# Projecting q and k ahead of v for the next batch, in a fused transformer layer

## The chip, the cores and the metric

The kernel runs on one core of one Trainium2 chip. The metric is the time of one execution on the device in microseconds (us). The core has five engines with a queue of instructions each, worked through in order: TensorE (PE in the profile), VectorE (DVE), ScalarE (ACT), GpSimd (POOL) and SyncE (SP), which here does nothing but wait and issue DMAs. ScalarE and GpSimd issue some DMAs too. Engines meet through semaphores only.

## The reference

For 32 batches of 512 tokens: embedding rows of 256 values, causal attention with 16 heads of 16 values and ALiBi, and a feed-forward with ternary weights, each behind a layer norm and with its residual.

```python
h = take(weight, x)                                  # 32 x 512 x 256
q, k, v = split(layernorm(h) @ W_attn.T)             # 16 heads of 16
s = q @ k.T / 4 + slope[head] * (j - i), causal
y = softmax(s) @ v
h = h + y @ W_proj.T
n = layernorm(h)
h = h + relu(n @ Wq1.T + b1) @ Wq2.T + b2            # Wq in {-1, 0, 1}
```

## The kernel before

The kernel is a pipeline over batches. Every engine runs the same loop, `iteration(t, par)` for t = -1 to 33 (all but the first and last passes in a hardware loop), and each pass has 40 slots. A slot holds one unit of attention for batch t (`st_unit`, line 826: transposed scores, then the exponential on ScalarE at line 505 and the causal mask on GpSimd at line 415), one unit of plain scores for finding row maxima (`s_unit`, line 849, then VectorE at line 583; it runs 17 slots ahead, so from slot 23 on it belongs to batch t+1), and pieces of other work that the tables of slots at lines 114 to 133 deal out: the weighted sums with v (`PV_SLOT`), the front part of batch t+1, the output projection of batch t-1 (`PROJ_SLOT`, slots 13 and 14) and the feed-forward of batch t-1 (from slot 20 on). There is no scheduler: the tables set the order in which each engine meets its pieces, and each engine goes through the 40 slots in turn. An engine that waits in one slot holds all that its program has behind it.

The front part of batch t+1 uses one PSUM bank, `front_bank`, in turn: two transposes of x (slots 0 and 2), two projections of v (`v_project`, line 894), four of q and k (`qk_project`, line 884: n = 0 is q of heads 0 to 7, 1 is k of these heads, 2 and 3 are those of heads 8 to 15), and two transposes of row maxima. `front_bank_free` makes TensorE wait until the use before has been read out.

A projection of v is read out by one copy on ScalarE (line 534). A projection of q or k is split into three bf16 parts: ScalarE copies the high part (line 485), VectorE takes the rest (line 643), ScalarE copies the middle part (line 528, one slot on), and GpSimd computes the low part (`qk_low`, line 421, one slot on). The parts lie in `parts[:, n % 2]`; so projection n + 2 can begin to fill it only when the spread of n has landed. A spread (`spread`, line 304, transfers at line 312) is six DMAs of 128 KB on SP's queue, which bring the parts into `q_aug` or `k_aug`, the operands of the scores. SP waits for `qk_lo` before it.

The row maxima of a group of four heads are transposed (line 993, `MAX_SLOT`), split on VectorE one slot on (lines 615 to 622) and brought into `q_aug` by three small DMAs that ScalarE issues two slots on (line 493). `st_unit` of the group waits for them: those of group 1, transposed in slot 5, are issued in slot 7 and wanted in slot 10; group 2 has slots 15, 17 and 20.

The weighted sums come with row sums. These take a way round: `y_raw` is copied into `yT` and `denom` (SP, lines 339 and 340, slots 2, 12, 22 and 32), VectorE takes reciprocals (line 628, slot 6 for the second half of batch t-1), SP writes them to DRAM (line 347, slot 7) and loads them back, spread over 128 rows, as `inv_denom` (line 355, slot 9), GpSimd multiplies `yT` by them (line 441, slot 11), and then the output projection (line 908, slots 13 and 14) can start. The copy of `y_raw` in slot 12 waits for the output projection of the batch before, since both use `yT`. SP also stores the result in slot 5 and loads `res` in slot 10.

The order within a slot of SP's program decides which of these goes first:

```python
if slot in SPREAD_SLOT and present(t + 1):
    spread(t + 1, 1 - par, SPREAD_SLOT[slot])        # line 328
if slot % 10 == Y_OUT_AT:                            # line 330
    ...
if slot in INV_OUT_SLOT:                             # line 341, {28: 0, 7: 1}
    ...
if slot - 2 in INV_OUT_SLOT:                         # line 349
    ...
```

In ScalarE's program a slot has the exponential, then the DMAs of maxima (`max_out`), then the copies of the front part.

Of the kernel before, what the change touches and what calls it, by code (L numbers as in the profile page):

```python
# [72 lines left out]
def present(b):  # L73
    return isinstance(b, Batch) or 0 <= b < NB


def upto(b, per, n):

    return b.times(per, n) if isinstance(b, Batch) else b * per + n


def wait(eng, sem, per, b, n):

    if present(b) and (isinstance(b, Batch) or b * per + n > 0):
        eng.wait_ge(sem, upto(b, per, n))
# [15 lines left out]
def st_blocks(n):  # L101
# [3 lines left out]
    if n < 8:  # L105
# [6 lines left out]


XT_SLOT = {0: 0, 2: 1}
V_SLOT = {4: 0, 6: 1}
QK_SLOT = {9: 0, 13: 1, 18: 2, 21: 3}
MAX_SLOT = {5: 1, 15: 2, 25: 3, 34: 4}
PV_SLOT = {6: 0, 0: 1, 2: 2}
PROJ_SLOT = {13: 0, 14: 1}
# [5 lines left out]
INV_SLOT = {27: 0, 6: 1}  # L125
INV_OUT_SLOT = {28: 0, 7: 1}
NORM_SLOT = {33: 0, 11: 1}
SPREAD_SLOT = {13: 0, 15: 1, 22: 2, 23: 3}
STAT2_LAG, NORM2_LAG = 1, 3
B2_SLOT = {20: 0, 23: 1}  # L130
OUT_ADD_SLOT = {32: 0, 3: 1}
# [8 lines left out]
OUT_BANK_GROUPS = (1, 2)  # L140
FRONT_USES = sorted([(s, "xt", n) for s, n in XT_SLOT.items()] + [(s, "qk", n) for s, n in QK_SLOT.items()]
                    + [(s, "v", n) for s, n in V_SLOT.items()]
                    + [(s, "max", n) for s, n in MAX_SLOT.items() if n not in OUT_BANK_GROUPS])
# [14 lines left out]
def block_program(nc, x, table, w_attn, w_proj, w1, b1, w2, b2, q_const, k_const, out):  # L158
    with ExitStack() as ctx:
# [137 lines left out]
        def _(sp):  # L297
            def load_ids(b):
                wait_alone(sp, emb_in, 64, b - 1, 64)
                with nc.allow_non_contiguous_dma(reason="2 KB of ids"):  # L300
                    src = x[bass.ds(row(b), 1), :].rearrange("o (j p) -> p (o j)", p=P)
                    sp.dma_start(ids[:], src).then_inc(ids_in, 16)

            def spread(b, par, n):

                aug, given = (q_aug, Q_PARTS) if n % 2 == 0 else (k_aug, K_PARTS)
                h0 = 8 * (n // 2)
                wait_alone(sp, qk_lo, 4, b, n + 1)
                wait_alone(sp, st_mm, 40, b - 2, 40)
                for k, part in enumerate(given):  # L310
                    dst = aug[ALIBI_ROWS + k:ALIBI_ROWS + PART_ROWS:TERMS, par, h0:h0 + 8, :]
                    sp.dma_start(dst.rearrange("p h t -> p (h t)"), parts[:, n % 2, part, :]).then_inc(aug_in[n], 16)  # L312

            def iteration(t, par):
                for slot in range(SLOTS):
# [10 lines left out]
                    if slot == 0 and present(t) and present(t + 2):  # L326
                        load_ids(t + 2)
                    if slot in SPREAD_SLOT and present(t + 1):
                        spread(t + 1, 1 - par, SPREAD_SLOT[slot])
                    if slot % 10 == Y_OUT_AT:  # L330
# [51 lines left out]
        def _(pool):  # L382
# [35 lines left out]
            def qk_low(b, n):  # L418
                pool.wait_ge(qk_mid, upto(b, 4, n + 1))
                wait(pool, aug_in[(n - 2) % 4], 96, b if n >= 2 else b - 1, 96)  # L420
                pool.tensor_tensor(parts[:, n % 2, 2, :], qk_rest[:], parts[:, n % 2, 1, :],  # L421
                                   ALU.subtract).then_inc(qk_lo, 1)
# [20 lines left out]
            def reciprocal_root(b, which, half):  # L443

                t0, t1 = (0, NT) if which == 0 else (2 * half, 2 * half + 2)
                wait_alone(pool, ln_step[which], 2 * NT, b, 2 * NT if which == 0 else 4 * half + 4)
                pool.tensor_scalar(rstd[:, which, t0:t1], mean_var[:, which, t0:t1, 1], EPS, None,
                                   ALU.add).then_inc(rstd_step[which], 1)
                pool.wait_ge(rstd_step[which], upto(b, 2 + 2 * which, 2 * half + 1))
                pool.tensor_tensor(rstd[:, which, t0:t1], rstd[:, which, t0:t1], neg_half[:, t0:t1],  # L450
                                   ALU.pow).then_inc(rstd_step[which], 1)

            def iteration(t, par):
                for slot in range(SLOTS):
# [10 lines left out]
                    if slot == max(LN1_STAT_SLOT) + 1 and present(t + 2):  # L465
                        reciprocal_root(t + 2, 0, 0)
                    if slot - 1 in QK_SLOT and present(t + 1):
                        qk_low(t + 1, QK_SLOT[slot - 1])
                    if slot in B2_SLOT and present(t - 1):
# [12 lines left out]
        def _(act):  # L482
            def split_high(dst, src, mm, done, per, b, n):
                wait(act, mm, per, b, n + 1)
                act.copy(dst, src).then_inc(done, 1)  # L485
# [21 lines left out]
            def iteration(t, par):  # L507
                for slot in range(SLOTS):
# [8 lines left out]
                    if slot in XT_SLOT and present(b):  # L517
                        n = XT_SLOT[slot]
                        wait(act, qk_mm, 4, b - 1, 4)
                        split_high(xT_hi[:, n, :], front_bank[:], xt_mm, xt_hi, 2, b, n)  # L520
                    if slot in QK_SLOT and present(b):
                        n = QK_SLOT[slot]
                        wait(act, aug_in[(n - 2) % 4], 96, b if n >= 2 else b - 1, 96)
                        split_high(parts[:, n % 2, 0, :], front_bank[:], qk_mm, qk_hi, 4, b, n)
                    if slot - 1 in QK_SLOT and present(b):
                        n = QK_SLOT[slot - 1]
                        act.wait_ge(qk_r, upto(b, 4, n + 1))
                        act.copy(parts[:, n % 2, 1, :], qk_rest[:]).then_inc(qk_mid, 1)  # L528
                    if slot in V_SLOT and present(b):
                        n = V_SLOT[slot]  # L530
                        act.wait_ge(v_mm, upto(b, 2, n + 1))
# [228 lines left out]
        def _(pe):  # L760
# [127 lines left out]
            def v_project(b, n):  # L888
                terms = [(w, xx, c) for c in range(CC)
                         for w, xx in ((wv_hi, xT_hi), (wv_hi, xT_lo), (wv_lo, xT_hi))]  # L890
                for j in range(2):
                    tok = slice(P * (2 * n + j), P * (2 * n + j) + P)
                    for i, (w, xx, c) in enumerate(terms):
                        ins = pe.matmul(front_bank[:, C * j:C * j + C], xx[:, c, tok], w[:, c, :], start=(i == 0),  # L894
                                        stop=(i == len(terms) - 1))
                ins.then_inc(v_mm, 1)
# [62 lines left out]
            def iteration(t, par):  # L959
                for slot in range(SLOTS):  # L960
# [10 lines left out]
                    b = t + 1  # L971
                    front = slot in XT_SLOT or slot in QK_SLOT or slot in V_SLOT
                    if front and present(b):
# [5 lines left out]
                        else:  # L979
                            v_project(b, V_SLOT[slot])  # L980
                    if slot in MAX_SLOT:
# [73 lines left out]
```

## Time and profile before

| what | value |
|---|---|
| time, median of 3 runs | 2251.43 us (2250.68 to 2258.94) |
| profiled execution: its own time | 2262.15 us |
| its span from first to last instruction | 2260.4 us |
| TensorE busy | 2031.3 us, 90% |
| VectorE busy | 1679.5 us, 74% |
| ScalarE busy | 1359.5 us, 60% |
| GpSimd busy | 1326.8 us, 59% |
| chain that ended last: share on TensorE | 73% |
| mean granted clock of TensorE | 0.962 |

Busy shares are means over the span. The time of the profiled execution is that of one run with the profiler on; it is compared with the median of the runs only through differences. In the rows of the trace a queue's name ends in q where an engine issues a DMA (SPq, ACTq); the time of such a row is that of issuing, not of the transfer.

### The profile page before, as it was taken

The page shows a single profiled execution, that of the slowest core. Times are in us where ns is not written, and L with a number is a line of the kernel's source. Part 1 is how long each engine was busy: PE and PEld are TensorE (multiplying, and loading weights), DVE is VectorE, ACT ScalarE, POOL GpSimd, SP SyncE. Part 2 cuts the span into 40 slices and gives each one's busy share as a digit, 9 for nine tenths or more (in the row PEclk, how much of TensorE's full clock was granted, in tenths as well). Part 3 has the DMA queues.
Part 4 walks back from the last instruction along what each step waited for, and adds up shares of the span by engine and source line. Part 5 has one row for each costly group of instructions (what it writes and reads, how often), then busy time and mean ns, then how long its engine had stood idle before and what let it go on. Part 6 is the DMA issues. An engine that isn't in the chain of part 4 may idle for free.

```text
span 2260.4 us, 60487 instructions
## 1 busy us (share of the span) xinstructions
PE 2031.3 (90%) x16562; PEld 1439.2 (64%) x16562; DVE 1679.5 (74%) x5864; ACT 1359.5 (60%) x2625; POOL 1326.8 (59%) x2187
## 2 busy tenths in 40 slices
PE   2789998999989999999989999999999999999986
PEld 2446666666666666666667666666666666666655
DVE  5578787877777787777777778777777778777751
ACT  0356665666666566666656666565666656666663
POOL 2246665556666565665656666565566655566553
PEclk6799999999999999999999999999999999999998
DMA  3233333223333223333322333332233332233310
GB/s 94 71 92 93 93 106 95 82 72 99 84 104 102 79 79 89 92 95 104 97 73 77 91 93 106 100 90 74 83 93 94 106 93 83 68 92 94 94 40 27
DMA packets 196073, 197.22 MB, mean 87 GB/s; under 512 B 49818, under 2 KB 170778, under 8 KB 195610
## 3 DMA queue, kind: packets, MB, share of 16 engines
q1 hardware_dynamic: 177236, 174.24, 26.9%
q0 software_dynamic: 6144, 16.79, 2.8%
q8 instruction: 156, 2.56, 0.5%
q10 hardware_dynamic: 12288, 1.60, 0.4%
q14 instruction: 249, 2.04, 0.3%
HBM read 37.85 MB, written 17.83 MB: 25 GB/s over the span
## 4 chain that ended last, share of the span: by engine, by line
PE 73%; DVE 6%; issue 6%; DMA 5%; SPq 3%; ACT 3%; ACTq 3%; POOL 1%; DVEq 0%; POOLq 0%
PE pv_bank L867 12%; PE st_bank L826 11%; PE ffn_bank L935 11%; PE acc_bank L955 10%; PE s_bank L849 10%; PE front_bank L884 6%; PE front_bank L894 4%; PE acc_bank L908 3%; ACTq L493 2%; DMA q_aug<-parts 2%; SPq L312 2%; PE ffn_bank L908 2%; PE front_bank L875 2%; DMA q_aug<-m_parts 2%; DVE s_bank L583 1%
## 5 line engine op out<-in xcount | busy, mean ns | idle before, releaser
L583 DVE CUSTOM_DVE_ANT_0 s_bank<-s_bank,mask 128x512 f32<-128x512 f32 (+3 forms) x2048 | 964.2, 510 | 240.3 <-PE s_bank L849 237.0
L505 ACT ACTIVATE prob<-st_bank 128x512 f32<-128x512 f32 x1280 | 737.0, 598 | 478.5 <-PE st_bank L826 323.6
L415 POOL TENSOR_SCALAR_AFFINE_SELECT prob<-prob 128x256 f32<-128x256 f32 (+1 forms) x1280 | 463.4, 371 | 637.1 <-ACT prob L505 629.6
L849 PE MATMUL s_bank<-k_aug,q_aug 102*128 102x512 bf16 (+3 forms) x2048 | 498.2, 305 | 69.9 <-DVE row_max L583 67.3
L826 PE MATMUL st_bank<-q_aug,k_aug 112*128 112x128 bf16 (+3 forms) x3584 | 512.1, 248 | 52.2 <-issue 22.0
L826 PEld LDWEIGHTS st_bank<-q_aug,k_aug 112*128 112x128 bf16 (+1 forms) x3584 | 243.2, 99 | 257.9 <-ACT prob L505 109.7
L428 POOL TENSOR_TENSOR h_lo<-h_full,h_hi 128x512 fp32r<-128x512 f32 x256 | 328.2, 1282 | 124.6 <-ACT h_hi L561 121.7
L867 PE MATMUL pv_bank<-prob,v_aug 128*32 128x512 f32 (+3 forms) x4096 | 358.4, 445 | 0.2 <-POOL prob L415 0.2
L935 PE MATMUL ffn_bank<-x2T_hi,w1T 128*128 128x256 f32 x1024 | 286.4, 312 | 37.8 <-ACT h_full L557 18.9
L583 DVE DVE_READ_ACCUMULATOR2_ANT row_max<- 128x1 f32 x2048 | 283.4, 138 | 0.7
L849 PEld LDWEIGHTS s_bank<-k_aug,q_aug 102*128 102x128 bf16 x2048 | 184.0, 99 | 130.4 <-DVE row_max L583 94.5
L935 PE MATMUL ffn_bank<-x2T_lo,w1T 128*128 128x256 f32 x1024 | 256.9, 283 | 0.0
L557 ACT ACTIVATE h_full<-ffn_bank,b_col 128x256 f32<-128x256 f32 x512 | 214.5, 473 | 62.8 <-PE ffn_bank L935 59.0
L935 PEld LDWEIGHTS ffn_bank<-x2T_hi,w1T 128*128 128x128 f32 x1024 | 195.3, 191 | 74.2 <-ACT h_full L557 29.4
L955 PE MATMUL acc_bank<-w2T,h_hi 128*128 128x256 f32 x1024 | 223.1, 300 | 2.0 <-POOL h_lo L428 2.0
L643 DVE TENSOR_TENSOR qk_rest<-front_bank,parts 128x512 f32<-128x512 f32 x128 | 88.5, 691 | 163.0 <-ACT parts L485 163.0
L955 PE MATMUL acc_bank<-w2T,h_lo 128*128 128x256 f32 x1024 | 205.2, 282 | 0.0
L935 PEld LDWEIGHTS ffn_bank<-x2T_lo,w1T 128*128 128x128 f32 x1024 | 196.5, 192 | 1.7
L867 PEld LDWEIGHTS pv_bank<-prob,v_aug 128*32 128x32 f32 x4096 | 94.3, 109 | 139.6 <-issue 116.6
L421 POOL TENSOR_TENSOR parts<-qk_rest,parts 128x512 bf16<-128x512 f32 x128 | 148.7, 1162 | 57.4 <-ACT parts L528 55.5
L955 PEld LDWEIGHTS acc_bank<-w2T,h_hi 128*128 128x128 f32 x1024 | 159.5, 191 | 34.7 <-POOL h_lo L428 28.2
L561 ACT CAST h_hi<-h_full 128x512 fp32r<-128x512 f32 x256 | 158.6, 619 | 10.2
(111 smaller groups left out, 2928.9 us busy)
## 6 DMA issues: line engine op xcount, KB each, us to landing
q_aug<-parts SPq DMA_DIRECT2D x384, 128.0 KB, 2.4
k_aug<-parts SPq DMA_DIRECT2D x384, 128.0 KB, 2.5
res<-emb SPq DMA_DIRECT2D x32, 512.0 KB, 4.7
yT<-y_raw SPq DMA_DIRECT2D x128, 128.0 KB
inv_denom<-inv_scratch SPq DMA_DIRECT2D x64, 256.0 KB
out<-res SPq DMA_DIRECT2D x32, 512.0 KB, 3.0
q_aug<-m_parts ACTq DMA_DIRECT2D x384, 4.0 KB, 1.8
emb<-table,ids POOLq DMA_INDIRECT x128
```

What stands on the lines that cost most here:

```text
L415: pool.affine_select(out=v, in_=v, compare_op=ALU.is_ge, fill=0.0, base=0, pattern=pat, channel_multiplier=-1).then_inc(zero_done, 1)
L421: pool.tensor_tensor(parts[:, n % 2, 2, :], qk_rest[:], parts[:, n % 2, 1, :], ALU.subtract).then_inc(qk_lo, 1)
L428: pool.tensor_tensor(h_lo[:, 2 * u:2 * u + 2, :], h_full[:, n % 2], h_hi[:, 2 * u:2 * u + 2, :], ALU.subtract).then_inc(f1_lo, 1)
L505: act.activation(prob[:, m, :], st_bank[n % 2][:], ACT.Exp).then_inc(exp_done, 1)
L557: act.activation(h_full[:, n % 2, i, :], ffn_bank[:, 256 * i:256 * i + 256], ACT.Relu, bias=b1_col[:, 2 * u + i:2 * u + i + 1]).then_inc(f ...
L561: act.copy(h_hi[:, 2 * u:2 * u + 2, :], h_full[:, n % 2]).then_inc(f1_hi, 1)
L583: ins = dve.tensor_tensor_reduce(bank_cols, bank_cols, mask[:, T - w:T], 1.0, MASKED, ALU.add, ALU.max, row_max[:, g % 2, GH * h + qb:GH * ...
L826: ins = pe.matmul(st_bank[n % 2][:, col + a - q0:col + z - q0], k_aug[0:rows, par, GH * g + h, q0:q0 + P], q_aug[0:rows, par, GH * g + h, ...
L849: ins = pe.matmul(s_bank[n % 2][:, col:col + w], q_aug[0:K_SCORES, bp, GH * g + h, qb * P:qb * P + P], k_aug[0:K_SCORES, bp, GH * g + h, 0 ...
L867: ins = pe.matmul(pv_bank[32 * h:32 * h + 32, q0:T], v_aug[:, par, kb, GH * g + h, :], prob[:, unit, col:col + T - q0], start=(kb == 0), s ...
L935: ins = pe.matmul(ffn_bank[:, 256 * i:256 * i + 256], w1T[:, c, P * f:P * f + P], xx[:, c, 256 * half:256 * half + 256], start=(k == 0), s ...
L955: ins = pe.matmul(acc_bank[:, C * j:C * j + C], hh[:, f, P * j:P * j + P], w2T[:, f, :], start=first, stop=last, skip_group_check=True)
```

## The change

Only tables change: q and k of heads 0 to 7 are projected in slots 4 and 7 in place of 9 and 13, v in slots 10 and 13 in place of 4 and 6, and the spreads of the four projections stand in slots 6, 9, 20 and 23 of SP's program in place of 13, 15, 22 and 23. All engines read the same tables, so the copies, remainders and low parts move with their projections.

```diff
 XT_SLOT = {0: 0, 2: 1}
-V_SLOT = {4: 0, 6: 1}
-QK_SLOT = {9: 0, 13: 1, 18: 2, 21: 3}
+QK_SLOT = {4: 0, 7: 1, 18: 2, 21: 3}
+V_SLOT = {10: 0, 13: 1}
@@
-SPREAD_SLOT = {13: 0, 15: 1, 22: 2, 23: 3}
+SPREAD_SLOT = {6: 0, 9: 1, 20: 2, 23: 3}
```

## Rows read from the trace of the kernel before

**Rows 1.** Waits of TensorE: total us, times, longest.

```profile
PE ffn_bank L935 <- DVE x2T_lo L677: 18.8, 19, 2.3
PE st_bank L826 <- DMA q_aug<-m_parts: 16.3, 14, 2.1
PE acc_bank L908 <- POOL yT L441: 12.2, 4, 9.8
```

**Rows 2.** Timeline of SP's queue, one pass: start, duration, instruction, tile, count.

```profile
1031.57 0.64 SPq L355 DMA_DIRECT2D inv_denom<-inv_scratch  x1
...
1047.46 4.40 SPq L312 DMA_DIRECT2D k_aug<-parts  x6
1055.08 3.77 SPq L312 DMA_DIRECT2D q_aug<-parts  x6
```

**Rows 3.** Timeline of TensorE, the same pass.

```profile
1023.50 0.47 PE L894 MATMUL front_bank<-wv_hi,xT_hi 128*128 128x256 f32 x1
...
1032.54 0.39 PE L826 MATMUL st_bank<-q_aug,k_aug 112*128 112x128 bf16 x2 [0.15 <-DMA q_aug<-m_parts]
...
1035.91 0.58 PE L884 MATMUL front_bank<-xT_hi,wqk_hi 128*128 128x512 f32 x1
...
1037.54 1.99 PE L908 MATMUL acc_bank<-wp,yT 128*128 128x256 f32 x8
```

**Rows 4.** The chain that ended last, in order of time, the same pass.

```profile
1030.71 1.71 DMA q_aug<-m_parts
...
1046.63 3.69 DMA q_aug<-parts
```

**Rows 5.** Timeline of ScalarE, same pass; in brackets the idle time before and its releaser.

```profile
1037.68 0.58 ACT L485 CAST parts<-front_bank 128x512 bf16<-128x512 f32 x1 [0.81 <-PE front_bank L884]
...
1045.61 1.90 ACTq L493 DMA_DIRECT2D q_aug<-m_parts  x3
...
1050.42 0.58 ACT L485 CAST parts<-front_bank 128x512 bf16<-128x512 f32 x1 [2.14 <-DMA q_aug<-parts]
...
1056.39 0.58 ACT L485 CAST parts<-front_bank 128x512 bf16<-128x512 f32 x1
...
1057.72 0.62 ACT L528 CAST parts<-qk_rest 128x512 bf16<-128x512 f32 x1 [0.26 <-DVE qk_rest L643]
```

**Rows 6.** Timeline of GpSimd, the same pass.

```profile
1036.11 1.30 POOL L441 TENSOR_TENSOR yT<-yT,inv_denom 128x512 f32<-128x512 f32 x1 [0.36 <-DMA inv_denom<-inv_scratch]
...
1053.75 1.18 POOL L421 TENSOR_TENSOR parts<-qk_rest,parts 128x512 bf16<-128x512 f32 x1
...
1058.42 1.16 POOL L421 TENSOR_TENSOR parts<-qk_rest,parts 128x512 bf16<-128x512 f32 x1 [0.15 <-ACT parts L528]
```

**Rows 7.** Timeline of VectorE, the same pass.

```profile
1025.89 0.70 DVE L583 CUSTOM_DVE_ANT_0 s_bank<-s_bank,mask 128x512 f32<-128x512 f32 x1 [0.72 <-PE s_bank L849]
...
1027.59 0.28 DVE L622 TENSOR_TENSOR m_parts<-m_rest,m_parts 16x128 bf16<-16x128 f32 x1 [0.25 <-DVE m_parts L620]
...
1038.30 0.69 DVE L643 TENSOR_TENSOR qk_rest<-front_bank,parts 128x512 f32<-128x512 f32 x1 [1.14 <-ACT parts L485]
...
1045.09 0.40 DVE L622 TENSOR_TENSOR m_parts<-m_rest,m_parts 16x128 bf16<-16x128 f32 x1
```

**Rows 8.** Timeline of all engines near the end, pass t = 31.

```profile
2161.58 0.62 SPq L355 DMA_DIRECT2D inv_denom<-inv_scratch  x1
...
2166.12 1.26 POOL L441 TENSOR_TENSOR yT<-yT,inv_denom 128x512 f32<-128x512 f32 x1 [2.96 <-DMA inv_denom<-inv_scratch]
...
2167.43 3.58 PE L908 MATMUL acc_bank<-wp,yT 128*128 128x256 f32 x8 [1.94 <-POOL yT L441]
```

**Rows 9.** Busy time by stretch: length, PE, PEld, DVE, ACT, POOL, clock, DMA, GB/s.

```profile
2168.00:2170.00 2.00, 2.00 (x6) 1.62 (x5) 0.00 (x0) 0.00 (x0) 0.12 (x1) 0.50 0.00 0
```

**Rows 10.** The page, granted clock in 40 slices of the span.

```profile
PEclk6799999999999999999999999999999999999998
```

**Rows 11.** Span and mean granted clock of the core.

```profile
core 0: 2260.4 us, clock 0.962
```

## The prediction

> **What bounds the kernel now.** I read the page first: TensorE is busy nearly all the time (the table above), so what counts is where it still stands still, and what of the change puts new standing time there. The waits of TensorE name these places [rows 1]. They are small. Those that the change can touch hold 18.8 us in all where the feed-forward waits for `x2T_lo` and 16.3 us where the transposed scores wait for the spread of the maxima (both mostly slot 20). The output projection waits for the normalised `yT` only 4 times in the whole run, 12.2 us in all.
>
> Then I read one pass in the middle of the run, queue by queue. There the first spread (q of heads 0 to 7) stands in slot 13 of the program but is issued much later. On SP's queue it comes behind the copy of `y_raw` in slot 12, which waits until the output projection of the batch before (slots 13 and 14 on TensorE, from 1037.54 [rows 3]) is over. The last of its six transfers goes out at 1046.63 and takes 3.69 us to land [rows 4], and ScalarE, which wants the same half of `parts` for the third projection, stands idle for 2.14 us until 1050.42 [rows 5]. That is the stall that earlier spreads can take away. But the same SP queue carries, between slots 7 and 10, the reciprocal denominators: the load of `inv_denom` is issued at 1031.57 [rows 2], GpSimd begins to normalise `yT` at 1036.11, having waited 0.36 us for it [rows 6], and TensorE begins the projection at 1037.54 [rows 3], 5.97 us after the issue. So this load has no slack worth naming, and the change puts two spreads ahead of it.
>
> **The change, part by part.** It adds and removes no instruction. Four projections change places, with what ScalarE, VectorE and GpSimd do behind each. Twelve transfers of 128 KB move forward on SP's queue in each pass: six ahead of the write of `inv_scratch` (slot 7), six ahead of the load of `inv_denom` (slot 9, where the spread stands first in the code), and all ahead of the load of `res` (slot 10) and the copy of `y_raw` (slot 12).
>
> Spreads 2 and 3, from 22 to 20 and in 23 as before: nothing. The third projection's low part ends on GpSimd at 1053.75 + 1.18 = 1054.93 [rows 6], and SP issues that spread at 1055.08 [rows 2]; it waits for the data and not for its slot, and what it is moved past in slots 20 and 21 is empty.
>
> When can spread 1 be issued? It needs the low part of the second projection, now in slot 7. I follow that chain with durations of this pass.
> - The first projection takes the place of v's at 1023.50 [rows 3]. The second projection of before started at 1035.91 [rows 3] and its first copy on ScalarE at 1037.68 [rows 5]: 1.77 us. So the copy is at 1025.27, and VectorE's remainder 0.62 us later (1037.68 to 1038.30 [rows 5, 7]), at 1025.89. That is just where VectorE was idle for 0.72 us [rows 7]; it pushes the row maximum of slot 5 and, behind it, the split of group 1's maxima by about 0.61 us (its own 0.69 less the overlap), so the last step of the split goes from 1027.59 [rows 7] to 1028.20.
> - ScalarE's order in slot 7 is: exponential, the three transfers of those maxima, then the copy of the second projection. The transfers followed the split's last step by 0.52 us and took 1.90 us in group 2 (1045.09, then 1045.61 [rows 5, 7]); here 1028.7 to 1030.6. The second projection itself is over by then (started after 1027.6). So its copy is at about 1030.7.
> - From this copy to the middle part 1.33 us (1056.39 to 1057.72), from there to GpSimd's low part 0.70 us (1058.42), which takes 1.16 to 1.18 us [rows 5, 6]: ready at 1033.9, spread 1 issued from 1034.1.
> - Its six issues hold SP for 4.40 us [rows 2]: the load of `inv_denom` comes at about 1038.7, 7.1 us later than now.
>
> What that delays: `inv_denom` lands 4.54 us after the issue, in the pass above and at the end of the run alike (1031.57 to 1036.11; 2161.58 to 2166.12 [rows 2, 6, 8]), and TensorE starts the projection 1.31 us after GpSimd starts to normalise [rows 8]. So the projection starts at 1038.7 + 5.85 = 1044.5 in place of 1037.54: **7.0 us later**. TensorE itself is there earlier: the maxima of group 1 land between 1.7 us [rows 4] and 3 us (an estimate, beside the 3.69 us of a spread's transfer) after their issue, at 1032.3 to 1033.6; slots 10 to 13 took 1032.54 to 1037.54 with one projection of 1.63 us in them [rows 3] and now have two, hence 6.6 us: it arrives at 1038.9 to 1040.2 and stands 4 to 6 us. So what is lost or won in slots 4 to 12, the wait of slot 10 for those maxima too, is swallowed; the delay of the projection is the whole price. GpSimd stands meanwhile with the masks of slots 11 to 14 queued behind its wait; the weighted sum of slot 16 wants them, and that comes after the projection anyway. The load of `res`, now behind `inv_denom`, is wanted by GpSimd's gather in slot 14, later again.
>
> The load now also stands behind six transfers in flight. No row shows this pair. Below, the price is nothing, as the load of 512 KB that follows it now follows it still, and nothing makes it faster. Above, it is the rest of the spread: its last transfer lands 3.69 us after its issue began [rows 4], about 3.1 us after it ended, and the issue of `inv_denom` ends some 0.9 us after that end; so 2.2 us. I take 0.6, near the lower end, since spaced issues of 0.7 us leave little queued. The Trainium skill, page "DMA: Bandwidth & Descriptors", section "Queues, rings and completion order", says that descriptors are consumed in ring order and that the semaphore write lands only after every earlier write of that DMA engine, across its queues. By that rule the upper end of 2.2 us would hold, a rival below.
>
> What comes back: with the spreads done long before slot 18, the waits of slot 20 go. Their two rows hold 18.8 + 16.3 = 35.1 us [rows 1] over some 30 passes, 1.2 us a pass at most; a part of the second belongs to slots 10 and 30, so I take 1.0, with 0 and 1.2 as ends. TensorE's other regular wait, for the row maxima in slot 18, stays: there VectorE works through additions, statistics and the split of the maxima in one row from the end of the projection on.
>
> The clock: after a stall of 1.94 us for the same `yT` at the end of the run, the eight matmuls of the projection took 3.58 us in place of 1.99, with the granted clock at 0.50 (the 1.2 GHz level) in the stretch [rows 3, 8, 9]. A stall of 4 to 6 us in each pass should do this each time: 1.6 us a pass. Against it, the run has such dips already. The PEclk row has 0.6 and 0.7 in its first two slices of 56.5 us [rows 10]; these lose 22 + 17 = 39 of the 86 us that a mean of 0.962 [rows 11] leaves out, so 47 us lie in the rest, about 1.5 us a pass, mostly behind the stalls of slots 18 to 20. Some of these go with slot 20, others remain; so 0.1 to 1.6, and I take 1.0.
>
> Sum: 7.0 + 0.6 - 1.0 + 1.0 = 7.6 us in each pass that has both a projection and a next batch to prepare. These are the passes 1 to 30: 30 x 7.6 = 228 us. In the two passes before, no `inv_denom` of slot 9 is loaded; I take nothing for them (a few us either way). The profiled execution took 2262.15 us; it lies 10.7 us above the median of the three runs, 2251.43, so I add the 228 to the median: **2480 us**, 10% more.
>
> **Rivals.** (A) The forecast: the load of `inv_denom` is 7 us late, 2480 us. With the ends of the terms, 30 x (7.0 + 0 - 1.2 + 0.1) = 177 and 30 x (7.0 + 2.2 - 0 + 1.6) = 324: 2428 to 2575.
>
> (B) The load lands behind the whole spread: with 2.2 in place of 0.6 the sum is 30 x 9.2 = 276, 2527 us. For it speaks the 3.69 us [rows 4]; against it, that SP needs 0.7 us for each issue (4.40 us for six [rows 2]), so that few can be waiting. The rule of the Trainium skill cited above speaks for it too.
>
> (C) The stall is shorter: ScalarE reaches the copy of the second projection ahead of my chain, or spread 1's issues go faster, and the load is late by 4 us instead of 7. Then TensorE stands 2 us, the sum is 30 x 4.6 = 138, some 2390 us. Against it: each link is a duration from this trace, and ScalarE's order in slot 7 is fixed.
>
> (D) Faster: the spread's issues don't hold the load back. The point from which this decides is an issue of `inv_denom` by about 1032: then the projection starts as now, the 35 us of slot 20 go, and perhaps half of the 47 us of clock with them: 2251 - 35 - 23 = 2193 us. Against it stands the order of the code: the load is behind a wait for a result that exists only at 1033.9.
>
> (E) The change moves nothing that matters (as with spreads 2 and 3): 2251 us. It would need slack of 7 us in front of the projection; the trace has 0.36 us.
>
> **How the numbers follow.** A 0.60, B 0.18, C 0.13, D 0.05, E 0.04. The range 2385 to 2570 takes in A with its ends nearly whole, B and C. Measurements of this kernel tell about 0.5% from no change, which is 11 us: faster 0.05, same 0.04, slower 0.91.
>
> **What would show it.** The issue of `inv_denom` some 21 us after the start of slot 0 instead of 14; GpSimd's waits for it, 0.36 us in the pass above, at 5 us or more in each; the output projection waiting for `yT` some 30 times, 120 to 180 us in all instead of 12.2; its first eight matmuls at 3 us or more; ScalarE's waits for the spread of q near nothing, and those of slot 20 gone. The prediction is wrong if `inv_denom` is issued on time, if TensorE reaches slot 13 later than the load for a reason before it (a longer wait for the maxima in slot 10), or if the slots after the projection shrink by several us in return.

## The result and the profile after

The changed kernel takes 2486.55 us in the median of four runs (2483.55 to 2489.71), the kernel before 2251.18 us: a ratio of 1.104 (95% interval 1.101 to 1.106), 235 us more. The profiled execution took 2486.78 us. Its span and clock, to be set beside [rows 11]:

```profile
core 0: 2484.8 us, clock 0.933
```

Where TensorE waits now (total us, times, longest), to be set beside [rows 1]:

```profile
PE s_bank L849 <- DVE row_max L583: 115.1, 127, 1.7
PE acc_bank L908 <- POOL yT L441: 108.4, 32, 9.9
PE st_bank L826 <- DMA q_aug<-m_parts: 24.3, 37, 2.1
...
PE ffn_bank L935 <- DVE x2T_lo L677: 9.1, 23, 0.5
```

The output projection waits for `yT` in every pass, 108.4 us in place of 12.2. The wait for `x2T_lo` has halved; the one for the maxima has grown. The first line is not among [rows 1]. Before, it read:

```profile
PE s_bank L849 <- DVE row_max L583: 67.3, 52, 1.9
```

GpSimd's wait for the denominators, first in the kernel after and then in the one before:

```profile
POOL yT L441 <- DMA inv_denom<-inv_scratch: 258.8, 33, 10.4
```

```profile
POOL yT L441 <- DMA inv_denom<-inv_scratch: 24.6, 29, 10.4
```

One pass in the middle of the run. SP's queue, in the columns of [rows 2]:

```profile
1048.84 3.85 SPq L312 DMA_DIRECT2D q_aug<-parts  x6
1052.92 0.41 SPq L347 DMA_DIRECT2D inv_scratch<-denom  x1
1054.53 3.78 SPq L312 DMA_DIRECT2D k_aug<-parts  x6
1058.54 0.68 SPq L355 DMA_DIRECT2D inv_denom<-inv_scratch  x1
```

Both spreads now go out ahead of the load of `inv_denom`. In the same pass ScalarE ([rows 5] before):

```profile
1045.43 0.58 ACT L485 CAST parts<-front_bank 128x512 bf16<-128x512 f32 x1 [0.90 <-PE front_bank L884]
...
1049.27 1.81 ACTq L493 DMA_DIRECT2D q_aug<-m_parts  x3
1051.20 0.58 ACT L485 CAST parts<-front_bank 128x512 bf16<-128x512 f32 x1 [2.82 <-PE st_bank L826]
...
1052.54 0.62 ACT L528 CAST parts<-qk_rest 128x512 bf16<-128x512 f32 x1 [0.26 <-DVE qk_rest L643]
```

and GpSimd ([rows 6] before):

```profile
1053.24 1.16 POOL L421 TENSOR_TENSOR parts<-qk_rest,parts 128x512 bf16<-128x512 f32 x1 [0.42 <-ACT parts L528]
...
1063.10 1.26 POOL L441 TENSOR_TENSOR yT<-yT,inv_denom 128x512 f32<-128x512 f32 x1 [8.11 <-DMA inv_denom<-inv_scratch]
```

The chain is to be read here as it was forecast: the second copy (1051.20) comes behind the three transfers of maxima, the low part ends at 1054.40, the spread goes out at 1054.53, the load at 1058.54, it lands 4.56 us later, and GpSimd has stood for 8.11 us. TensorE, the same pass ([rows 3] before):

```profile
1043.68 0.58 PE L884 MATMUL front_bank<-xT_hi,wqk_hi 128*128 128x512 f32 x1
...
1051.81 0.39 PE L849 MATMUL s_bank<-k_aug,q_aug 102*128 102x384 bf16 x2 [1.32 <-DVE row_max L583]
1052.79 0.39 PE L826 MATMUL st_bank<-q_aug,k_aug 112*128 112x128 bf16 x2 [0.59 <-DMA q_aug<-m_parts]
...
1064.49 3.77 PE L908 MATMUL acc_bank<-wp,yT 128*128 128x256 f32 x8 [3.16 <-POOL yT L441]
```

From the projection of slot 4 to the output projection it is 1064.49 - 1043.68 = 20.81 us; before it was 1037.54 - 1023.50 = 14.04 us [rows 3]. The difference, 6.8 us, in some 30 passes is 203 of the 235 us. The mean over the passes says the same, 21.1 in place of 14.2 us; the rest of a pass, from the output projection to the next slot 4, is 0.8 us longer (53.4 in place of 52.6 us). That rest is the clock less what slot 20 gave back. The busy time by stretch, in the columns of [rows 9], around that projection:

```profile
1062.00:1064.00 2.00, 0.00 (x0) 0.00 (x0) 0.00 (x0) 0.00 (x0) 0.90 (x1) 0.89 0.40 127
1064.00:1066.00 2.00, 1.50 (x4) 1.24 (x5) 0.00 (x0) 0.00 (x0) 1.11 (x4) 0.50 0.00 0
...
1068.00:1070.00 2.00, 2.00 (x8) 1.60 (x7) 1.42 (x4) 0.60 (x1) 0.41 (x1) 0.50 0.04 8
1070.00:1072.00 2.00, 2.00 (x12) 1.53 (x12) 1.30 (x6) 0.19 (x1) 1.42 (x3) 0.90 0.00 0
```

The granted clock is at 0.50, the 1.2 GHz level, from the end of the stall until past 1070.

### The profile page after: what moved, and what is told of

Its sections match the earlier page's. It is cut to its first block, busy times and chain, and to the rows that moved or that the text cites. A ratio compares the mean times of both kernels' runs of the same rounds, so it can differ in the third digit from the quotient of the medians.

```text
span 2484.8 us, 60487 instructions
## 1 busy us (share of the span) xinstructions
PE 2124.4 (85%) x16562; PEld 1488.8 (60%) x16562; DVE 1702.8 (69%) x5864; ACT 1355.4 (55%) x2625; POOL 1322.8 (53%) x2187
## 4 chain that ended last, share of the span: by engine, by line
PE 59%; issue 12%; DVE 11%; DMA 5%; POOL 4%; ACT 3%; ACTq 3%; SPq 2%; DVEq 0%; POOLq 0%
PE ffn_bank L935 10%; PE acc_bank L955 10%; PE st_bank L826 9%; PE pv_bank L867 8%; PE s_bank L849 8%; PE front_bank L884 5%; PE acc_bank L908 4%; DMA inv_denom<-inv_scratch 3%; ACTq L493 3%; DVE s_bank L583 3%; SPq L312 2%; PE ffn_bank L908 2%; POOL yT L441 2%; PE front_bank L875 2%; DVE stats L590 1%
## 5 line engine op out<-in xcount | busy, mean ns | idle before, releaser
L849 PE MATMUL s_bank<-k_aug,q_aug 102*128 102x512 bf16 (+3 forms) x2048 | 501.4, 306 | 116.9 <-DVE row_max L583 115.1
L826 PE MATMUL st_bank<-q_aug,k_aug 112*128 112x128 bf16 (+3 forms) x3584 | 516.0, 249 | 48.9 <-DMA q_aug<-m_parts 24.3
L867 PE MATMUL pv_bank<-prob,v_aug 128*32 128x512 f32 (+3 forms) x4096 | 379.1, 469 | 0.3 <-POOL prob L415 0.2
L441 POOL TENSOR_TENSOR yT<-yT,inv_denom 128x512 f32<-128x512 f32 x64 | 80.9, 1264 | 258.8 <-DMA inv_denom<-inv_scratch 258.8
L908 PE MATMUL acc_bank<-wp,yT 128*128 128x256 f32 x256 | 111.1, 610 | 108.4 <-POOL yT L441 108.4
L651 DVE TENSOR_TENSOR res<-acc_bank,res 128x512 f32<-128x512 f32 x32 | 22.1, 692 | 233.4 <-PE acc_bank L908 233.4
```

What stands on the lines that cost most here:

```text
L826: ins = pe.matmul(st_bank[n % 2][:, col + a - q0:col + z - q0], k_aug[0:rows, par, GH * g + h, q0:q0 + P], q_aug[0:rows, par, GH * g + h, ...
L849: ins = pe.matmul(s_bank[n % 2][:, col:col + w], q_aug[0:K_SCORES, bp, GH * g + h, qb * P:qb * P + P], k_aug[0:K_SCORES, bp, GH * g + h, 0 ...
L867: ins = pe.matmul(pv_bank[32 * h:32 * h + 32, q0:T], v_aug[:, par, kb, GH * g + h, :], prob[:, unit, col:col + T - q0], start=(kb == 0), s ...
L908: ins = pe.matmul(proj_bank[n][:, C * j:C * j + C], yT[:, c, tok], wp[:, c, :], start=(c == 0), stop=(c == CC - 1))
```

## The experiments

The theory is that the order on SP's queue makes the loss: the spreads stand ahead of the way of the denominators. The rivals are that the new order of the projections makes it, that the bytes in flight make it, and that the clock costs nothing. Each ratio is to the kernel before, run on the same chip; the changed kernel has 1.104.

**Spread 1 behind the load.**

```diff
 # kernel after
-SPREAD_SLOT = {6: 0, 9: 1, 20: 2, 23: 3}
+SPREAD_SLOT = {6: 0, 10: 1, 20: 2, 23: 3}
```

> The changed kernel with spread 1 one slot later (10 in place of 9), so that it stands behind the load of inv_denom; the projections and spread 0 stay as changed. Theory (the load is late because SP issues the spreads ahead of it): the load is issued about 17.6 us after the start of slot 0 in place of 21.3, bound by the write of inv_scratch that still stands behind spread 0; GpSimd can normalise at 22.1 and the projection starts at 23.5 to 24 in place of 27.2. That is 3.3 us a pass, and with most of the clock that the shorter stall gives back 4 to 5 us: 2330 to 2390 us. Rival (the new order of the projections costs the time, in the waits of slots 8 to 10, and the load only fills it): at most 1 us a pass, 2450 us or more.

Ratio 1.037 (1.035 to 1.040); at the 2251 us of before that is 2335 us, inside the theory's range. SP's queue in one pass, and TensorE's wait for `yT` over the run:

```profile
1062.69 3.93 SPq L312 DMA_DIRECT2D q_aug<-parts  x6
1066.87 0.38 SPq L347 DMA_DIRECT2D inv_scratch<-denom  x1
1070.16 0.68 SPq L355 DMA_DIRECT2D inv_denom<-inv_scratch  x1
...
1071.81 4.17 SPq L312 DMA_DIRECT2D k_aug<-parts  x6
```

```profile
PE acc_bank L908 <- POOL yT L441: 26.6, 15, 9.8
```

One number, 9 or 10, is worth 6.6 points. What stays late is the write of `inv_scratch`, behind spread 0: in the mean it goes out 9.5 us after the start of slot 4's projection, where it was 6.2 us in the kernel before. In 12 of the 32 passes it also lands later: the load, which waits for it, is issued 3.29 us after the write in this pass, and was 1.82 us after it in the kernel before (the write at 1029.75 in the pass of [rows 2]); over all passes the means are 2.5 and 1.8 us. TensorE still waits 15 times.

**Both spreads behind the load.**

```diff
 # kernel after
-SPREAD_SLOT = {6: 0, 9: 1, 20: 2, 23: 3}
+SPREAD_SLOT = {10: 0, 11: 1, 20: 2, 23: 3}
```

> The changed kernel with spreads 0 and 1 in slots 10 and 11, both behind the load of inv_denom; the projections stay as changed. Theory: the load is issued at about 14.1 us as before the change, so only what the order of the projections costs TensorE in slots 8 to 10 remains, some 1.5 to 2 us a pass, less 0.7 us that slot 20 gives back: 2270 to 2310 us. Rival (the order of the projections itself is the cause): 2450 us or more. If the order of the projections costs nothing at all: 2230 us.

Ratio 1.024 (1.022 to 1.026), 2305 us at the time of before: the upper part of the theory's range. So the order of the projections does cost: 2.4 points are left, net of what the earlier spreads give back, with the load only 1.2 us later than before (9.2 us after the start of slot 4's projection in the mean, 8.0 before). TensorE's waits in this kernel show the place of it:

```profile
PE s_bank L849 <- DVE row_max L583: 125.5, 139, 1.7
...
PE acc_bank L908 <- POOL yT L441: 12.0, 2, 10.0
```

The wait for `yT` is back at its old 12 us; the wait for row maxima is 58 us above before's 67.3. In the pass of the changed kernel above it is the 1.32 us of slot 9: slots 5 to 9 now hold one projection where they held two, and VectorE, which has a remainder, the split of the maxima and a reciprocal there, can't keep up. One step of that split has also become slower. In the changed kernel, then in the kernel before:

```profile
1047.88 0.83 DVE L620 CAST m_parts<-m_rest 16x128 bf16<-16x128 f32 x1
```

```profile
1027.13 0.21 DVE L620 CAST m_parts<-m_rest 16x128 bf16<-16x128 f32 x1
```

It now meets GpSimd's low part of the first projection:

```profile
1047.47 1.17 POOL L421 TENSOR_TENSOR parts<-qk_rest,parts 128x512 bf16<-128x512 f32 x1 [0.42 <-ACT parts L528]
```

In all 31 passes of the changed kernel the step ends 0.08 us after the low part does; its mean there is 1.01 us. That is some 0.8 us of VectorE's delay a pass, beside the remainder; how the wait divides between them was not tested. In the changed kernel the wait for row maxima is there too (115.1), and its length costs nothing, as TensorE would wait in slot 13 anyway.

**Spread 0 behind the write, ahead of the load.**

```diff
 # kernel after
-SPREAD_SLOT = {6: 0, 9: 1, 20: 2, 23: 3}
+SPREAD_SLOT = {8: 0, 9: 1, 20: 2, 23: 3}
```

> The changed kernel with spread 0 in slot 8 in place of 6: behind the write of inv_scratch, but still ahead of the load of inv_denom, and spread 1 stays in slot 9. Theory (the last thing ahead of the load counts, which is spread 1 with its wait for the second projection): the write goes out at about 12.2 us again, but the load still at about 21.3, and the time stays within 1% of the changed kernel, 2465 to 2510 us. Rival (each spread ahead of the way of the denominators adds its own 3.5 us): 3.5 us a pass come back, about 2380 us.

Ratio 1.125 (1.123 to 1.127): slower than the changed kernel by 2.1 points, which neither had expected. SP's queue:

```profile
1074.07 0.33 SPq L347 DMA_DIRECT2D inv_scratch<-denom  x1
1074.70 3.85 SPq L312 DMA_DIRECT2D q_aug<-parts  x6
1078.78 3.77 SPq L312 DMA_DIRECT2D k_aug<-parts  x6
1082.78 0.68 SPq L355 DMA_DIRECT2D inv_denom<-inv_scratch  x1
```

The theory had SP wait for the data of spread 1. Here it waits for nothing: the three follow each other without a gap, and the load comes when the twelve issues are through, 8.71 us after the write (5.62 us in the changed kernel). In slot 6 spread 0 held up the write (9.3 us after the start of slot 4's projection in the median, 7.2 us here), but SP then had to wait for the data of spread 1 all the same (1053.33 to 1054.53 in the pass of the changed kernel), so the time was free. What counts is the time of SP's queue, issues and waits together, not the last item alone.

**The kernel before, with spread 0 in slot 11.**

```diff
 # kernel before
-SPREAD_SLOT = {13: 0, 15: 1, 22: 2, 23: 3}
+SPREAD_SLOT = {11: 0, 15: 1, 22: 2, 23: 3}
```

> The kernel before with one number changed: spread 0 in slot 11 in place of 13, behind the load of inv_denom and ahead of the copy of y_raw in slot 12 that holds it up. Theory (the stall that earlier spreads can remove is that of slot 20): ScalarE's wait for the spread of q goes, TensorE's 18.8 us for x2T_lo and part of the 16.3 us for the maxima go, and perhaps 10 us of clock: 2215 to 2235 us, 0.7 to 1.6% faster than before. Rival (the row maxima in slot 18 take the place of the wait that is removed): no change, 2245 us or more.

Ratio 0.994 (0.992 to 0.996), 0.6% faster, just short of the forecast. ScalarE's wait for the spread of q, before:

```profile
ACT parts L485 <- DMA q_aug<-parts: 41.2, 27, 2.9
```

and here, then two of TensorE's waits here:

```profile
ACT parts L485 <- DMA q_aug<-parts: 2.8, 1, 2.8
```

```profile
PE st_bank L826 <- DMA q_aug<-m_parts: 17.9, 17, 1.9
...
PE ffn_bank L935 <- DVE x2T_lo L677: 1.5, 5, 0.5
```

So the earlier spread removes 17.3 of the 18.8 us for `x2T_lo`, and the time falls by 14 us. The wait for the maxima stays (16.3 us before); spread 1 still goes out beside them, but no run tests that this is why.

**TensorE kept busy while it waits.**

```diff
 # kernel after, out_project, n == 0
-pe.wait_ge(y_nrm, upto(b, 2, 2))
 wait(pe, out_add, 2, b - 1, 2)
 wait(pe, m_step, 16, b + 1, 4 * 1 + 2)
+for _ in range(8):
+    pe.matmul(acc_bank[:], w1T[:, 0, 0:P],
+              w2T[:, 0:2, :].rearrange("p a c -> p (a c)"), start=True, stop=True)
+pe.wait_ge(y_nrm, upto(b, 2, 2))
```

> The changed kernel with eight matmuls of 128 x 512 added in each pass while the output projection waits for yT (their result is overwritten). They need about 1.9 us at the 2.4 GHz level and 3.8 us at the 1.2 GHz level, the wait is 3.3 us in the mean. Theory (about 1 us of the 7.6 us a pass is the clock that falls in the stall): the first eight matmuls of the projection take 2.0 to 2.5 us in the mean in place of 3.5, and 0.7 to 1.8 us a pass come back: 2430 to 2465 us, ratio to the kernel before 1.080 to 1.095. Rival (the clock costs nothing, as TensorE has slack behind the projection): the ratio stays at 1.10.

Ratio 1.084 (1.080 to 1.088). One pass of TensorE, the added matmuls and the projection:

```profile
1039.07 2.00 PE L903 MATMUL acc_bank<-w2T,w1T 128*128 128x512 f32 x8
...
1042.55 1.99 PE L911 MATMUL acc_bank<-wp,yT 128*128 128x256 f32 x8 [1.48 <-POOL yT L441]
```

The projection takes 1.99 us in place of 3.77 in this pass, with the granted clock at 1.00, and 2.2 in place of 3.5 us in the mean over the run. More work made the kernel 2.0 points faster than the changed one, some 44 us or 1.5 us a pass: that much at least of the loss was the clock.

**Six other DMAs ahead of the load, in the kernel before.**

```diff
 # kernel before, ahead of the load of inv_denom
+if c == 1:
+    wait_alone(sp, dump_in, 96, b - 1, 96)
+    for k in range(6):
+        sp.dma_start(dump[k], wp[:, 0, :]).then_inc(dump_in, 16)
 sp.dma_start(inv_denom[:], ...).then_inc(inv_in[c], 16)
```

(Left out here: the scratch tensor `dump`, its semaphore `dump_in`, and a wait for the last of these DMAs at the end of the program.)

> The kernel before, with its projections and spreads where they were, and six DMAs of 128 KB added on SP's queue right ahead of the load of inv_denom of slot 9 (they copy a constant weight to a scratch tensor that nobody reads). Theory (what is issued ahead of the load delays the projection by its issue time, whatever it carries): the load is issued some 4 us later, 18 us after the start of slot 0, and the projection starts 4 us later; with the clock that falls in the stall 4.0 to 5.5 us in each of 32 passes: ratio 1.055 to 1.080. Rival (the new order of the projections is needed for the loss): ratio below 1.02. Rival (the load also waits behind the bytes): GpSimd starts 6 us or more after the issue of the load in place of 4.6.

Ratio 1.057 (1.052 to 1.062), with the old order of projections and spreads. SP, GpSimd and TensorE in one pass:

```profile
1004.89 2.78 SPq L360 DMA_DIRECT2D dump<-wp  x6
1007.71 0.65 SPq L361 DMA_DIRECT2D inv_denom<-inv_scratch  x1
```

```profile
1012.50 1.26 POOL L448 TENSOR_TENSOR yT<-yT,inv_denom 128x512 f32<-128x512 f32 x1 [3.51 <-DMA inv_denom<-inv_scratch]
```

```profile
1013.89 1.99 PE L915 MATMUL acc_bank<-wp,yT 128*128 128x256 f32 x8 [2.92 <-POOL yT L448]
```

The load is late by some 3 us (the six issues take 2.78) and not by the 4 expected, since these DMAs need 0.46 us of issue each; GpSimd starts 4.79 us after its issue (4.54 before); and 0.057 x 2251 / 32 passes = 4.0 us a pass is lost. So a late load alone makes a loss of this kind, some 1 us a pass above its own delay. In this pass the clock held through the stall (1.00, the projection in 1.99 us). Without the first and last passes the stalls are 3.2 us in the mean, as in the changed kernel, but the projection behind them took over 2.5 us in 19 of 32 passes here and in 30 of 32 there. There TensorE had already waited in slots 8 to 10, here hardly ever; whether that is the reason was not tested.

**The same six DMAs behind the load.**

```diff
 # kernel before, behind the load of inv_denom: the same five lines
 sp.dma_start(inv_denom[:], ...).then_inc(inv_in[c], 16)
+if c == 1:
+    ...
```

> The same six added DMAs, but right behind the load of inv_denom. Theory (order on SP's queue counts, not the bytes): the load is issued as before, lands at most 0.5 us later, and the ratio is 0.998 to 1.010. Rival (the bytes in flight slow the load): GpSimd starts 6 us or more after the issue, the ratio is 1.02 or more.

Ratio 0.995 (0.992 to 0.997): the same bytes one place further back cost nothing, and the kernel even became faster, which the theory had not. In one pass, SP and GpSimd:

```profile
1022.52 0.65 SPq L357 DMA_DIRECT2D inv_denom<-inv_scratch  x1
1023.36 2.81 SPq L361 DMA_DIRECT2D dump<-wp  x6
1026.40 0.53 SPq L327 DMA_DIRECT2D res<-emb  x1
```

```profile
1027.74 1.30 POOL L448 TENSOR_TENSOR yT<-yT,inv_denom 128x512 f32<-128x512 f32 x1
```

GpSimd doesn't wait here any more. What is new is that the load of `res` (512 KB) is issued 3.9 us after that of `inv_denom` and not 0.84 us. The next run tests this.

**The load of `res` behind the landing of `inv_denom`.**

```diff
 # kernel before, slot 10 of SP
 wait_alone(sp, emb_in, 64, t, 64)
+wait_alone(sp, inv_in[1], 16, t - 1, 16)
 ...
 sp.dma_start(res[:, par], emb[:, par]).then_inc(res_in, 16)
```

> The kernel before with one wait added: SP issues the load of res of slot 10 only when the load of inv_denom has landed. Theory (in the run with six added DMAs behind the load it was the later load of res, not the DMAs, that gave time back, because the load of inv_denom then lands some 0.3 us earlier and nothing waits for res): GpSimd starts to normalise about 18.4 us after the start of slot 0 in place of 18.7, ratio to before 0.993 to 0.998. Rival (what came back there is the alignment of other work or chance): ratio 0.998 to 1.003. If the gather in slot 14 comes to wait for res: above 1.003.

Ratio 0.995 (0.993 to 0.997). SP's queue and GpSimd:

```profile
1028.63 0.65 SPq L356 DMA_DIRECT2D inv_denom<-inv_scratch  x1
1032.25 0.52 SPq L326 DMA_DIRECT2D res<-emb  x1
```

```profile
1032.78 1.28 POOL L442 TENSOR_TENSOR yT<-yT,inv_denom 128x512 f32<-128x512 f32 x1
```

SP, which waits for the landing, goes on at 1032.25: the load landed within 3.6 us of its issue, where it needed 4.54 with the load of `res` close behind [rows 2, 6].

**Both of the last gains together.**

```diff
 # kernel before
-SPREAD_SLOT = {13: 0, 15: 1, 22: 2, 23: 3}
+SPREAD_SLOT = {11: 0, 15: 1, 22: 2, 23: 3}
 ...
+wait_alone(sp, inv_in[1], 16, t - 1, 16)
```

> Both: spread 0 in slot 11 of the kernel before and the load of res behind the landing of inv_denom. If the two effects are separate (stall of slot 20, landing of the load): ratio 0.987 to 0.992, ahead of both kernels of this study. Rival (the later spread meets the load of res and lands no earlier than needed, or the two effects are one): 0.993 to 0.997.

Ratio 0.991 (0.988 to 0.993): the two add up within the noise, 0.6 and 0.5 points alone and 0.9 together, and the result is ahead of both kernels.

## Why the prediction came out

It forecast 2480 us for the mechanism A, and 2486.55 us came, by that mechanism. Term by term:

- **The load of `inv_denom`, 7.1 us late.** Right: counted from the start of slot 4's projection it was issued after 1031.57 - 1023.50 = 8.07 us [rows 2, 3] and is now after 1058.54 - 1043.68 = 14.86, 6.8 us later. Spread 1 was issued 10.85 us after that start, some 0.3 us later than forecast, as the split of the maxima has a slower step than the forecast gave it; its six issues then took 3.78 us in place of 4.40. The two runs with spreads behind the load show the cause, and the one with six other DMAs shows that what they carry doesn't matter.
- **The spread in flight ahead of it, 0.6 us.** Wrong in size: it costs nothing, 4.56 us from issue to landing in place of 4.54. With that rival B falls. Its 2.2 us added up what runs side by side: the last of the spread's six transfers went out at about 1057.7 and, at the median of the profile's page, took 2.4 us from issue to landing:

```profile
k_aug<-parts SPq DMA_DIRECT2D x384, 128.0 KB, 2.4
```

So it was in at about 1060.1, 3 us before the load landed (1063.10). The Trainium skill's page "DMA: Bandwidth & Descriptors", section "Queues, rings and completion order", was cited for descriptors in ring order and a semaphore write behind all earlier writes of the engine; the trace does not speak against this rule, as by then the load had no earlier write of the spread to wait for. The load of 512 KB that follows changes nothing against before, as forecast, but in the kernel before it costs this transfer about 1 us, and the prediction had held that nothing could make it faster.
- **What comes back in slot 20, 1.0 us a pass.** Too much, though ScalarE's wait for the spread of q (41.2 us before) is gone as forecast: sorted by slot, the wait for `x2T_lo` fell from 18.8 to 9.1 us and that for the maxima in slot 20 from 8.0 to 0.8 us, together 0.6 us a pass. In all, the wait for the maxima rose, from 16.3 to 24.3 us, but 21.2 of these lie in slot 10 (0.59 us in the pass above), where the stall of slot 13 swallows them. There group 1 now meets spread 0: in the runs with spread 0 in slot 8 or 10 this wait is 12.7 and 12.0 us in all.
- **The clock, 1.0 us net of the dips that go.** Too low: the rest of the pass is 0.8 to 1.0 us longer although slot 20 gave 0.6 back, which leaves some 1.5 us for the clock (an estimate from these numbers). The filled wait, which gave back 1.5 us a pass, agrees. The forecast had the first eight matmuls at 3.6 us; they take 3.77 in the pass shown and 3.5 in the mean, and in the pass shown the clock stays at its lower level into the second eight.
- **TensorE stands 4 to 6 us.** Too long: 3.16 us in the pass, 108.4 us in all, where the prediction's signs named 120 to 180. It arrives later than forecast, since slots 8 and 9 wait for row maxima; the prediction had only the maxima of slot 10 in view. The clock falls behind these waits too, here in slot 10 of the same pass:

```profile
1054.00:1056.00 2.00, 2.00 (x17) 0.73 (x18) 0.92 (x5) 0.14 (x1) 1.00 (x3) 0.50 0.13 30
```

That the projection's delay swallows this was right in the changed kernel, and the run with both spreads behind the load shows its price where it isn't swallowed: 2.4 points.

So it is 6.8 us for the late load and 235 / 30 - 6.8 = 1.0 us for clock and slot 20 together, 7.8 in all; the forecast had 7.0, then 0.6 for the spread in flight, and the other two cancelling, 7.6 in all. The large term is right by its mechanism. The three small ones missed by about 0.5 us each, and that their errors nearly cancel, which puts the sum so close, is luck. Rival C (a shorter delay) is out by the issue times, D and E by the result. D's price was wrong too: with the load nearly on its old time the kernel is still 2.4 points slower than before, not faster. What slots 8 and 9 cost alone was read off the waits and not tested by an experiment of its own; what the dip of the clock behind them costs is open too.

## What to carry to other kernels

On a queue that works in order, look behind a moved item before you look at who wanted it early: a load with no slack behind it pays for every issue and every wait ahead. Ask each time what the queue does meanwhile; an issue is free only where the queue would have stood idle. And a stall of TensorE can cost more than its length, where the clock falls in it: in the changed kernel it did in nearly every pass, with six other DMAs ahead of the load in more than half.

## What the runs showed of the hardware

The time that SP needs to issue a DMA of 128 KB differs with its form: 0.64 us for those of the spreads (3.85 us for six), 0.46 us for plain copies of a tile to DRAM (2.78 us for six). Six transfers issued ahead left the landing of `inv_denom` where it was (4.56 and 4.54 us), while one of 512 KB issued 0.84 us behind it put it off by about 1 us. A step of VectorE that takes 0.21 us alone took 0.83 us when it met a GpSimd operation, and ended 0.08 us after it in all 31 passes. And eight matmuls of no use, in a wait that stays, made the kernel 2.0 points faster.
